# A vision tower with attention and a routed feed-forward: rows normalised, routed and scattered between the attention's steps

**Trace summary.** How to read it: one execution, slowest core, us unless ns; L and a number is a source line. 1 busy time by engine, 2 the same in 40 slices (tenths; PEclk the granted TensorE clock), 3 DMA queues, 4 the chain that set the end, 5 groups by cost and what they waited for, 6 DMA issues and landing times.

```text
span 469.0 us, 11774 instructions
## 1 busy us (share of the span) xinstructions
PE 329.2 (70%) x4130; PEld 232.4 (50%) x4130; DVE 294.5 (63%) x911; ACT 205.4 (44%) x777; POOL 266.2 (57%) x308
## 2 busy tenths in 40 slices
PE   2999879999996424224110676999999999999000
PEld 2666547777764202102100343777777777777000
DVE  0000146666763698698698212799989999898181
ACT  1344545555642404105100331677777777777100
POOL 5076684444530004754777774477777777777451
PEclk9999999999997555555555555899999999999655
DMA  8900008777999800110114412333333333331391
GB/s 311 350 8 5 2 6 339 226 213 182 284 197 258 181 0 24 52 40 29 51 46 124 158 51 57 73 92 88 84 99 95 100 94 95 94 85 27 109 361 48
DMA packets 48212, 55.56 MB, mean 118 GB/s; under 512 B 8125, under 2 KB 37922, under 8 KB 48160
## 3 DMA queue, kind: packets, MB, share of 16 engines
q1 hardware_dynamic: 39664, 43.86, 33.9%
q0 software_dynamic: 5824, 9.80, 6.4%
q10 hardware_dynamic: 2672, 1.21, 0.9%
HBM read 36.67 MB, written 20.25 MB: 121 GB/s over the span
## 4 chain that ended last, share of the span: by engine, by line
PE 49%; DVE 18%; POOL 14%; issue 8%; DMA 4%; ACT 3%; SPq 0%; DVEq 0%; POOLq 0%; ACTq 0%
PE bank L872 9%; POOL x_dram L538 6%; PE bank L884 6%; PE bank L714 6%; POOL y_dram L547 4%; PE bank L865 4%; PE bank L762 3%; DMA arena<-y_dram 3%; PE bank L814 3%; PE bank L770 3%; PE bank L784 3%; PE bank L798 3%; PE bank L792 3%; DVE arena L1126 2%; PE bank L776 1%
## 5 line engine op out<-in xcount | busy, mean ns | idle before, releaser
L547 POOL DMA_INDIRECT y_dram<-arena x106 | 108.5, 1024 | 42.0 <-issue 31.0
L1126 DVE COPY arena<-w 128x514 f32 x212 | 90.0, 466 | 14.1 <-PE bank L884 9.3
L675 ACT ACTIVATE arena<-bank,arena 128x64 f32<-128x64 f32 x318 | 76.8, 312 | 42.2 <-PE bank L872 41.9
L872 PE MATMUL bank<-arena 128*64 128x64 f32 x1696 | 73.7, 230 | 0.4 <-DVE arena L1130 0.3
L872 PEld LDWEIGHTS bank<-arena 128*64 128x64 f32 x1696 | 58.9, 139 | 14.7 <-DVE arena L1130 4.1
L538 POOL DMA_INDIRECT x_dram<-arena x48 | 47.4, 988 | 31.9 <-DVE arena L1074 17.6
L884 PE MATMUL bank<-arena 128*64 128x128 f32 x848 | 65.1, 275 | 0.3 <-ACT arena L675 0.3
L498 POOL TENSOR_TENSOR arena<-arena,wp 128x592 f32<-128x592 f32 x32 | 38.1, 1194 | 34.9 <-PE bank L776 34.8
L884 PEld LDWEIGHTS bank<-arena 128*64 128x64 f32 x848 | 45.1, 138 | 0.6 <-ACT arena L675 0.6
L685 ACT ACTIVATE arena<-bank,arena 128x128 f32<-128x128 f32 x106 | 40.0, 378 | 0.8 <-PE bank L884 0.6
L538 POOL DMA_INDIRECT x_dram<-w,arena x28 | 28.1, 1004 | 16.7 <-DVE arena L1074 8.8
(11 more groups left out here) (169 smaller groups left out, 594.2 us busy)
## 6 DMA issues: line engine op xcount, KB each, us to landing
w<-w_in SPq DMA_DIRECT2D x32, 514.0 KB, 5.5
w<-patches_in SPq DMA_DIRECT2D x8, 864.0 KB, 4.9
x_dram<-fill SPq DMA_DIRECT2D x4, 1722.5 KB, 16.2
arena<-x_dram SPq DMA_DIRECT2D x106, 65.0 KB
arena<-y_dram SPq DMA_DIRECT2D x18, 256.0 KB, 4.4
y_dram<-arena POOLq DMA_INDIRECT x106, 2.4
out<-arena ACTq DMA_DIRECT2D x18, 64.0 KB, 4.3
x_dram<-arena POOLq DMA_INDIRECT x48, 2.3
```

The lines of the kernel that those rows point to most:

```text
L547: g.indirect_dma_start(y_dram, bass.IndirectOffsetOnAxis(xg[:, slot, D:D + 1].bitcast(I32), 0), y_sb[:, slot], None, bounds_check=PICKED - ...
L675: last = s.activation(hidT[:, k % 2, half, x * HALF:(x + 1) * HALF], bank[2 + k % 2][:, col:col + HALF], ACT.Relu, bias=w_now[:, k % 3, x, ...
L872: last = t.matmul(out_[c * HALF:(c + 1) * HALF, col:col + HALF], w_now[:, k % 3, x, half * P + c * HALF:half * P + (c + 1) * HALF], xgT[:, ...
L1126: v.tensor_copy(w_now[:, j % 3, x], w[:, ds(e[x] * W_COLS, W_COLS)])
```

**Starting point.**

- time, median of 3: 468.64 us
- profiled execution, its time and its span: 470.85 us, 469.0 us
- busy: TensorE, VectorE, ScalarE, GpSimd: 329.2, 294.5, 205.4, 266.2 us
- embedding, q and k: 0 to about 66 us
- attention, 35 steps: about 66 to 150 us
- rows and routes; places of the last batch ready: 150 to 249.8 us
- page table, weights, `biases`, last scatters: 249.8 to 289.8 us
- experts: from 291.7 us
- mean granted clock of TensorE, share of full: 0.805

**Reference program.**

```python
h = patches @ w.T + b                      # 64 images, 36 patches, K = 768, 128 features
h = concat([cls_tok, h])                   # 37 tokens per image
x = layernorm(h)
scores = (einsum("bld,hd,bsd->bhls", x @ Wq.T, mixing, x @ Wk.T) + cb) / scale   # 8 heads
h = h + (softmax(scores) @ v) @ Wd.T + bd
x = layernorm(h)
c1 = top-2 softmax over 8 groups (x @ g1)  # each token: 2 groups ...
c2 = top-2 softmax over 8 experts per group  # ... times 2 experts = 4 picks of 64 experts
h = h + sum over picks of c1 * c2 * (relu(x @ W1 + b1) @ W2 + b2)
```

**Patch.** Four batches (4, 5, 5 and 5 tiles) in place of three, with three scatter buffers. A tile's `row` is placed in the step after its last token was projected; the six parts of a batch's `route` each go behind one attention step on VectorE, and GpSimd sends two indirect DMAs per step. By this plan the tiles' rows stand at steps 5, 7, 9, 10; 12, 17 to 20; 21, 23, 27 to 29; 30, 31, 36 to 38, and the routes begin at steps 11, 21, 30 and 39, so that the fourth lies behind the attention. `row` has one matmul that turns, centres and makes logits at once; ScalarE squares, takes the root and writes logits and copies. The projection's sum is now made by TensorE (`ident` times `hT` and `Wd`, in one accumulation), and ScalarE adds `bd` and writes `hT`. `biases` turns `hT` by the identity in the same accumulation as `c_all @ b2`, and VectorE copies it out. The pages are filled at steps 1 to 7, and 42 of 64 experts are loaded within the attention (22 after it, since activations now lie on their place).

```diff
-BATCHES = (0, 5, 12, TILES)
+BATCHES = (0, 4, 9, 14, TILES)
+RINGS = 3
+PARTS = 6
+        for b, (i0, i1) in enumerate(batches):
+            for i in range(i0, i1):
+                step = max(last_pair[i] + 4, row_step[-1] + 1 if row_step else 0)
+                while step in held:
+                    step += 1
+                row_step.append(step)
+            route_step.append(max(row_step[-1] + 1, route_step[-1] + PARTS if route_step else 0))
+            held |= {route_step[b] + k for k in (3, 4, 5)}
...
 GpSimd
-            for b in range(len(batches)):
-                dispatch(b)
+            for p in range(2, all_steps + 1):
+                if p < PAIRS:
+                    attend(p, p % 2, p, PAIRS)
+                for b in routed(p + 1, 0):
+                    prepare(b)
+                for b in routed(p, PARTS):
+                    sending.append(send(b))
+                if sending and next(sending[0], sending) is sending:
+                    sending.pop(0)
...
 ScalarE
+                if live(known, 3, n):
+                    act.wait_ge(S["project_mm"], p + 1)
+                    s.activation(hT[:, ds((p - 3) * PT, PT)], bank[6][:, 2 * P:2 * P + PT], ACT.Identity,
+                                 bias=wp[:, C_BD:C_BD + 1]).then_inc(S["h_added"], 1)
+            def row(i):
...
+                s.activation(row_square, bank[7][:, 0:P], ACT.Square, accum_out=row_sum[:, q]).then_inc(S["row_squared"], 1)
+                s.activation(row_log[:, q], row_sum[:, q], ACT.Ln, bias=eps[:, :], scale=1.0 / D).then_inc(S["row_logged"], 1)
+                s.activation(row_rstd[:, q], row_log[:, q], ACT.Exp, scale=-0.5).then_inc(S["rstd_done"], 1)
+                s.activation(logits[:, i], bank[7][:, P:P + NG + EXPERTS], ACT.Copy, scale=row_rstd[:, q]
+                             ).then_inc(S["logit_done"], 1)
+                s.activation(rows4[b % RINGS][:, i - batches[b][0], :, 0:D],
+                             bank[7][:, 0:P].unsqueeze(1).to_broadcast([P, PICKS, D]), ACT.Copy, scale=row_rstd[:, q]
+                             ).then_inc(S["xn_rowed"], 1)
...
 TensorE
-                    t.matmul(bank[7][:, 0:PT], wp[:, C_D:C_D + D], ctxT[:, :], start=True, stop=True
+                    sums = bank[6][:, 2 * P:2 * P + PT]
+                    t.matmul(sums, ident[:, :], hT[:, (p - 3) * PT:(p - 2) * PT], start=True, stop=False)
+                    t.matmul(sums, wp[:, C_D:C_D + D], ctxT[:, :], start=False, stop=True
+            def row(i):
...
+                t.matmul(bank[7][:, 0:P + NG + EXPERTS], hT[:, i * P:(i + 1) * P], to_rows[:, :], start=True, stop=True
...
-                t.matmul(bank[2 + r][:, 0:D], cT[:, r], b2[:, :], start=True, stop=True).then_inc(S["b2_mm"], 1)
-            steps(pe, TILES, 0, biases)
+                t.matmul(bank[2 + r][:, 0:D], hT[:, i * P:(i + 1) * P], ident[:, :], start=True, stop=False)
+                t.matmul(bank[2 + r][:, 0:D], cT[:, r], b2[:, :], start=False, stop=True).then_inc(S["b2_mm"], 1)
...
 VectorE
-                if live(known, 3, n):
-                    dve.wait_ge(S["project_mm"], p + 1)
-                    hp = hT[:, ds((p - 3) * PT, PT)]
-                    v.scalar_tensor_tensor(out=hp, in0=bank[7][:, 0:PT], scalar=wp[:, C_BD:C_BD + 1], in1=hp,
-                                           op0=ALU.add, op1=ALU.add).then_inc(S["h_added"], 1)
-            for b, (i0, i1) in enumerate(batches):
-                rows(b, i0, i1)
-                route(b, i0, i1)
+            for p in range(all_steps):
+                if p < PAIRS + 3:
+                    attend(p, p % 2, p, PAIRS)
+                for b in routed(p, 0):
+                    routing = route(b, *batches[b])
+                if routing:
+                    next(routing, None)
...
-                v.tensor_tensor(h_tok[:, i], bank[2 + i % 2][:, 0:D], h_tok[:, i], ALU.add).then_inc(S["base_done"], 1)
+                v.tensor_copy(h_tok[:, i], bank[2 + i % 2][:, 0:D]).then_inc(S["base_done"], 1)
```

More of the change, by code:

```diff
@@ L51 @@
 RING = 12
-BATCHES = (0, 5, 12, TILES)
-LARGEST = 7
-LATE = 8
+BATCHES = (0, 4, 9, 14, TILES)
+LARGEST = 5
+RINGS = 3
+LATE = 22
+LATE_RING = 6
+PARTS = 6
 FILLS = 4
@@ L95, in build @@
 def build(nc, patches, small, w_dram, b2_dram, out):
-    assert HALVES <= 2 * P and HALVES % FILLS == 0 and FILLS * QUAD * 2 == PAIRS and QUAD * 2 == GROUP and GROUPS_OF_IMAGES % 2 == 0
-    assert len(BATCHES) == 4 and LARGEST * PICKS * ROW <= LATE * W_COLS and LATE * PAIRS % EXPERTS == 0
+    assert HALVES <= 2 * P and HALVES % FILLS == 0 and QUAD * 2 == GROUP and GROUPS_OF_IMAGES % 2 == 0
     assert LARGEST == max(b - a for a, b in zip(BATCHES, BATCHES[1:])) and LARGEST * EXPERTS <= 512
+    assert LARGEST * PICKS * ROW <= LATE_RING * W_COLS and LATE % 2 == 0 and LATE_RING % 2 == 0
     with ExitStack() as ctx:
@@ L132, in build @@
         hT = sb("hT", [P, TP])
[L135 removed]
+        arena_words = 14600
         arena = sb("arena", [P, arena_words])
@@ L154, in at, with in_late @@
             return a
-        xnT = at([P, T + SPARE])
-        qT = at([P, T + SPARE])
-        kT = at([P, T])
+        late_words = [(EXPERTS - LATE) * W_COLS]
+        def in_late(n):
+            late_words[0] += n
+            assert late_words[0] <= (EXPERTS - LATE_RING) * W_COLS
+            return w[:, late_words[0] - n:late_words[0]]
+        xnT = in_late(T + SPARE)
+        qT = in_late(T + SPARE)
+        kT = in_late(T)
         bias_words = SPLITS * GT
         x_sb = w[:, bias_words:bias_words + K_CHUNKS * GP * GROUPS_OF_IMAGES].rearrange("p (g c n) -> p g c n", c=K_CHUNKS, n=GP)
[L163 to L168, removed]
         bias_parts = w[0:HEADS, 0:bias_words].bitcast(BF16).rearrange("p (r s t) -> p r s t", r=2, s=SPLITS)
@@ L215, in build @@
         tmp_i = at([P, LARGEST, 2, NE])
+        spot = at([P, LARGEST, EXPERTS])
+        used_start = used[0]
         seen = at([P, EXPERTS, LARGEST], BF16)
@@ L232, in build @@
         later = at([P, EXPERTS])
-        spot = at([P, LARGEST, EXPERTS])
-        cmp = at([P, 2, 3, EXPERTS])
         page_col = at([P, 2])
         page_expert = at([1, 2 * P], I32)
+        row_square = at([P, P])
+        row_sum = at([P, 2])
+        row_log = at([P, 2])
+        row_rstd = at([P, 2])
+        used[0] = used_embed
+        squares = at([P, GT])
+        spread = at([P, 2, GT])
+        inv = at([P, 2, GT])
+        cb_f = at([HEADS, 2, GT])
+        cb_r = at([HEADS, GT])
+        cb_m = at([HEADS, GT])
+        assert used[0] <= used_start
         used[0] = used_c
@@ L243, in build @@
         y_sb = at([P, RING, D])
-        used[0] = free_after_routing
+        used_expert = used[0]
+        used[0] = used_prod
+        cmp = at([P, 2, len(BATCHES) - 1, EXPERTS])
+        used[0] = max(used_expert, used_start)
         c_now = at([P, 2, 2, EXPERTS])
@@ L327, in sent, with batch_of, rows_at, routed @@
         def sent(b):
-            return sum(batches[k][1] - batches[k][0] for k in range(b % 2, b + 1, 2)) * PICKS
+            return sum(batches[k][1] - batches[k][0] for k in range(b % RINGS, b + 1, RINGS)) * PICKS
+        last_pair = [min(-(-(i + 1) * P // PT), PAIRS) - 1 for i in range(TILES)]
+        row_step, route_step, held = [], [], set()
+        for b, (i0, i1) in enumerate(batches):
[6 more added lines that the diff above has]
+            held |= {route_step[b] + k for k in (3, 4, 5)}
+        all_steps = route_step[-1] + PARTS
+        def batch_of(i):
+            return [b for b, (i0, i1) in enumerate(batches) if i0 <= i < i1][0]
+        def rows_at(step):
+            return [i for i in range(TILES) if row_step[i] == step]
+        def routed(step, part):
+            return [b for b in range(len(batches)) if route_step[b] + part == step]
         block = ctx.enter_context(nc.Block())
@@ L390, in _ @@
                     load_bias(p // QUAD + 2)
[L391 to L394, removed]
+                if p < 2 * FILLS and p % 2 == 1:
+                    fill_pages(p // 2)
+                if 2 * FILLS < p <= 2 * FILLS + late:
+                    load_w(p - 2 * FILLS - 1)
+            sp.wait_ge(S["km_done"], PAIRS)
+            sp.wait_ge(S["v_mm"], PAIRS + 1)
+            sp.wait_ge(S["probs_turned"], PAIRS + 1)
+            for p in range(late, PAIRS - LATE_RING // 2):
+                load_w(p)
             sp.wait_ge(dispatched[1], 16 * sent(1))
-            for p in range(late, PAIRS):
+            for p in range(PAIRS - LATE_RING // 2, PAIRS):
                 load_w(p)
-            for b in (len(batches) - 2, len(batches) - 1):
-                sp.wait_ge(dispatched[b % 2], 16 * sent(b))
+            for b in range(len(batches) - RINGS, len(batches)):
+                sp.wait_ge(dispatched[b % RINGS], 16 * sent(b))
             sp.wait_ge(S["tiles_known"], 1)
@@ L512, in _, with prepare, send @@
             split(GROUPS_OF_IMAGES - 1, (GROUPS_OF_IMAGES - 1) % 2, GROUPS_OF_IMAGES - 1, GROUPS_OF_IMAGES)
```

(152 more changed lines are left out.)

84 lines of the change are left out of this document (39 added, 45 removed).

**Forecast.** TensorE was taken to bound the attention, VectorE's routes next. Attention ends near 212 us, fourth route near 238, then 47 us: experts at about 285 in place of 291.7, the rest unchanged; gain about 8 us, 461 us, 449 to 473.

**Outcome.** The kernel now needs 2.0% more time.

The changed kernel takes 477.21 us (median of 4 runs, 476.47 to 481.1) against 468.63 us for the kernel before (median of 4): the ratio is 1.0199, 95% interval 1.0144 to 1.0255 (the medians alone give 1.018). It is slower by 8.6 us. The spans of the profiled executions differ by 5.5 us only (474.5 and 469.0), because that of before took 470.85 us, 2.2 us above its median. Most of that seems to lie in its attention: the kernel of Experiment 2, which is the same up to the biases, begins its last context at 145.3 us and the last operation of its last route at 247.7.

What follows compares the result with a forecast made beforehand.

Steps and rivals of the forecast that it cites:

- The end of the attention: Attention: lengthened by route parts, rows, identity and a lower clock, it ends near 212 us.
- 18 steps of 4.6 us with a route part: Attention: a step carrying a sixth of a route takes about 4.6 us in place of 2.5, costing about 37 us.
- the identity in the projection: Attention: the identity matmul costs about 0.2 us in each of 32 steps, 6 us.
- 16 rows: Attention: 16 rows, with ScalarE's chain, cost about 0.7 us each, 11 us.
- a lowered clock: Attention: TensorE's gaps in the routed steps may lower its clock, 8 us more.
- VectorE's routes set the pace of their steps: Behind TensorE, VectorE sets the pace: one route of five tiles takes 21 us, VectorE working 18.91 of it.
- The identity adds about 0.5 us to each tile, 9 us, so 14 + 24 + 9 = 47 us: After the last route: tables 14 us, biases 24, identity pass 9; experts start at about 285 us.
- The 14 us of tables: After the last route: tables take 14 us before the biases.
- the scatters would stop binding: After the fourth route: 20 scatters left at 1.27 us end 25 us later and no longer bind; the biases do.
- The last route: Behind the attention: some 29 us remain, three rows and the fourth route, which ends near 238 us.
- The stretch from there to the end: From the experts' start to the kernel's end: stays as it is.
- The slower side: Attention: half clock holds through much of it, unrouted steps take about 4 us, total 478 us; chance of slower 0.21.

Runs made afterwards that it cites:

- Experiment 2: The kernel before, with only the identity pass over h in biases added (TensorE's tile loop unrolled too): 481.79 us, ratio 1.0274 to the kernel before.

**Why the prediction was wrong.**

**The outcome.** The change was forecast to bring 8 us (461 us, 449 to 473); it cost 8.6 us (477.2). The main cause is the identity pass by which `biases` now fetches h: a matmul of `hT` by the identity in each of its 19 tiles. It lies on the chain that the experts wait for, at a granted clock of 0.50, and takes 0.73 us per tile: a tile went from 1.56 to 2.28 us, 13.8 us for 19 tiles. With this pass left out of the changed kernel (and h with it out of the output) it took 465.5 us, 0.7% less than the kernel before (ratio 0.9929, 0.9897 to 0.9960); with this pass alone put into the kernel before, that took 481.8 us, 12.9 us slower than before. How the change would do with h fetched in a cheaper way, no run shows.

**The end of the attention was forecast well, in part by luck.** It was to end near 212 us, 62 us later than before: 37 us for 18 steps of 4.6 us with a route part, 6 for the identity in the projection, 11 for 16 rows and 8 for a lowered clock. Its last context began at 209.0 us, 61.9 us later than in the trace before (147.1). But with all four routes put behind the attention, and two of the 16 rows with them, the last context still began at 172.5 us, 25.4 us later than before, where identity and 14 rows had been put at some 16 (6 and 14 times 0.7); in that run too TensorE stood 6.0 us for a load that the forecast didn't have. And the three routes with two rows and the fall of the clock came to 36.5 us, where some 46 had been worked out (37, 8 and twice 0.7). The two misses cancelled.

That VectorE's routes set the pace of their steps holds. With all of them behind the attention the kernel took 484.9 us: they cost 36.5 us in the attention and spared 45.0 us behind it, so that 8.5 us were gained. About 8 of the 36.5 us are a term that the forecast lacked: the operations of the first two routes took 43.6 us in the attention and 35.5 us behind it, since eight of them that coincided with a product on GpSimd (1.2 us) took 0.8 to 1.5 us more. That this product held them up is read from the times and not tested. The long parts of a route (several operations of 0.2 to 2.0 us on VectorE, one behind the other) stand in front of VectorE's next maximum and subtraction; then follow, in series, ScalarE's exponential, its row, and TensorE. The chain of waits of the changed kernel shows it around the end of the second route (start, length, what):

```profile
178.54 0.50 DVE arena L1122
179.07 0.73 DVE arena L1123
...
181.09 0.38 DVE arena L1004
181.50 0.48 DVE w L1006
182.00 0.45 ACT w L682
...
183.83 0.58 ACT arena L703
184.58 0.71 PE bank L862 x2
```

L1122 and L1123 belong to the route's last part, which ends at 181.1 us, L1004 and L1006 are the attention's maximum and subtraction, L682 the exponential, L703 the row's copies, L862 TensorE's projection. After TensorE had stood, its matmuls ran at half clock: after the wait that ended at 102.4 us the granted clock was 0.50 (to 106.0 us) and the four turnings of the probabilities took 0.85 us; before it they were 1.00 and 0.44 us. The mean granted clock was 0.87 in the attention, and 0.97 in the run without routes there, where TensorE was busy 96.4 us in place of 111.2.

**The step that failed: "The identity adds about 0.5 us to each tile, 9 us, so 14 + 24 + 9 = 47 us"** (tables, 19 biases tiles at 1.26 us, and the pass). From the end of the last route to the first expert tile it took 53.6 us (242.7 to 296.3). The identity was sized below the product it joins (0.79 us per tile in the rows before); it is the same kind of matmul, float32 with 128 columns, and its records took 15.1 us in sum, as the product's did, and lengthened a tile by 0.73 us. The base was short as well: the busy time of TensorE, 1.26 us per tile, isn't the period, since ScalarE's copy of the turned weights (0.28 us) stands in the same chain, so 19 tiles took 30 us before, not 24. The 14 us of tables, which held the first of those tiles, were 9.3 us and made up for most of that. So the pass came 4.8 us above its 9, the tiles 5.6 above their 24, the tables 4.7 below their 14, and about 1 us is left for the start and the end of the loop. The forecast saw rightly that the scatters would stop binding (the last began at 270.7 us) and the biases start to.

**The last route ended later than forecast.** It was to end near 238 us and ended at 242.7: the end of the third route, three rows and the fourth route took 33.7 us behind the attention. The prediction names 29 us for the three rows and the fourth route, and its sum (212 to 238) holds 26. With the term above (6.6 us) these 4.7 us moved the experts' start from the 285 us forecast to 296.3. The stretch from there to the end stayed almost as it was, as forecast (178.2 us, 177.3 before). That is 12 of the 16 us between 461 and 477; the rest is that the trace before was of an execution 2.2 us above its median, that of after 0.7 us below, and that the gain was rounded up from 6.7 to 8.

**The sign hung on small differences of large terms.** The forecast gain of 7 us at the experts' start was what its sum left of 74 us spared behind the attention (100 to 26), 62 added in it and 5 added behind the last route (42 to 47). The slower side had been seen in the clock only: 478 us if half clock held through much of the attention and each step without a route took about 4 us. Such steps took 2.7 to 2.8 us, or 3.6 to 3.7 with a row; that the time came out close to 478 is chance.

**Two other suspects.** TensorE stood 6.0 us for an attention bias load that lay behind page fills. With the fills spread over more steps that wait went, and the time was 476.5 us (474.0 to 478.4), not told apart from the changed kernel's; a gain of 2 to 3 us isn't ruled out. The load was released only at 102.4 us, 14.2 us after SyncE came to it. The Trainium skill, in "DMA: Bandwidth & Descriptors", section "Queues, rings and completion order", says that each DMA engine consumes the descriptors of a ring in order; the trace fits this and doesn't show it by itself, since SyncE spent 9.98 of the 14.2 us in issuing the load. The second suspect is cleared: with the projection's sum put back as it was (VectorE adds and writes the tokens) the kernel took 477.6 us: TensorE's 15.6 us of waits for ScalarE became 16.9 us of waits for VectorE.

**What to carry to other kernels.**

An engine with free time in the average of a stage takes in new work only in pieces that fit the free time of one step; here a step of 2.7 us left VectorE some 1.3 us, each of the first two routes came in six parts of 1.0 to 7.8 us, and of 45 us moved 36.5 came back as a longer stage. Look also at what other engines do in that stage: beside GpSimd's product eight of VectorE's operations took 0.8 to 1.5 us more. When a stage's other work gets out of the way, look at what binds next, and price what the change adds there: it was the chain of 19 tiles that waited behind the scatters before, and a pass forecast at 0.5 us took 0.73 us, 19 times. Check a forecast's parts and not only its sum: here the attention's end came out right with its parts some 9 us off either way. Take the period of a serial loop from two starts in the trace, not from the busy time of its busiest engine.

**What the runs showed that was not expected.**

A float32 identity matmul that accumulates isn't priced like a transpose: at the granted clock of 0.50 the turning of `c_all` (one record) took 0.42 us of the chain, the pass over h (two records, 128 columns as well) 0.80 us.

In the biases the granted clock stood at 0.50 over 44.3 us although TensorE was busy 36.6 us of them.

From 74 to 103 us the page fills (four of 1,722.5 KB) held the DMA engines at a share of 0.97 and 181 GB/s, and a load of 13.9 KB behind them kept TensorE's next step from going on until 102.4 us; SyncE spent 9.98 us in issuing that load, where the median of the eight was 0.29 us.

Eight of VectorE's route operations that ran while GpSimd multiplied the keys by the mixing weights took 0.8 to 1.5 us longer than the same operations behind the attention: one of 128 x 40 elements 1.47 us in place of 0.20, ending with GpSimd's. The attention's maximum and subtraction, which ran beside that product in other steps, took 0.47 us as ever.
